# A transformer block in split fp32: VectorE subtracts the low halves of all exponentials, GpSimd none

### Which function is being tuned?

```python
mods = (silu(c) @ ada_w + ada_b)[:, None, :]
m0, m1, m2, m3, m4, m5 = split(mods, 6)
y = layer_norm(x) * (1 + m1) + m0
q, k, v = split_heads(y @ qkv_w + qkv_b)
attn = softmax(q @ k.T / sqrt(36))
x = x + m2 * ((attn @ v) @ out_w + out_b)
y = layer_norm(x) * (1 + m4) + m3
x = x + m5 * (gelu(y @ w1 + b1) @ w2 + b2)
```

### What was edited?

In odd units VectorE's subtraction covers all 1024 columns instead of 512. GpSimd's subtraction, its semaphore, and TensorE's wait for that semaphore are gone. Nothing else is moved.

```diff
@@ GpSimd, for each head
-                pool.wait_ge(ehi_done, b * UN + 2 * h + 2)
-                pool.tensor_tensor(e_lo[:, 1, T:], e_f[:, 1, T:], f32(e_hi[:, 1, T:]), ALU.subtract
-                                   ).then_inc(elo_pool, 1)
@@ VectorE, for each unit
                 dve.wait_ge(ehi_done, n + 1)
-                cols = slice(0, T if unit % 2 else 2 * T)
-                dve.tensor_tensor(e_lo[:, unit % 2, cols], e_f[:, unit % 2, cols], f32(e_hi[:, unit % 2, cols]),
+                dve.tensor_tensor(e_lo[:, unit % 2, :], e_f[:, unit % 2, :], f32(e_hi[:, unit % 2, :]),
                                   ALU.subtract).then_inc(elo_done, 1)
@@ TensorE, product of a unit
                     if part == 1 and kk == 0:
                         pe.wait_ge(elo_done, b * UN + unit + 1)
-                    if part == 1 and kk == 1 and pair == 1:
-                        pe.wait_ge(elo_pool, b * H + h + 1)
```

More of the change, by code:

```diff
@@ L331, in conditioned_block @@
     elo_done = sem("elo_done")
-    elo_pool = sem("elo_pool")
     pv_done = sem("pv_done")
```

### Where does the old version spend its time?

One profiled execution on the slowest core, in us unless ns is written; L12 is line 12 of the kernel. 1 busy time (PEld: TensorE's weight loads), 2 busy tenths in 40 slices (PEclk: granted clock), 3 DMA queues, 4 the chain that ended last, 5 costly groups with the idle time before them and its releaser, 6 DMA issues.

```text
span 2306.2 us, 34637 instructions
## 1 busy us (share of the span) xinstructions
PE 2120.8 (92%) x11708; PEld 1745.8 (76%) x11708; DVE 1164.7 (51%) x1996; ACT 1032.4 (45%) x1338; POOL 463.3 (20%) x429
## 2 busy tenths in 40 slices
PE   5879989889899898998997699999999999999998
PEld 2457757767677577775784389898989898989897
DVE  3377588586775876858758723222222222222211
ACT  2157477475674764756747722323222322222321
POOL 0013324223232242332422500110101010101010
PEclk8999999999999999999999699999999999999999
DMA  8424233333243333323334221202020201011000
GB/s 262 144 71 130 89 116 107 100 108 105 82 137 106 104 102 98 120 95 101 113 111 128 83 83 54 81 1 72 0 72 0 72 0 59 12 32 39 21 32 21
DMA packets 117891, 188.19 MB, mean 82 GB/s; under 512 B 33402, under 2 KB 33402, under 8 KB 117164
## 3 DMA queue, kind: packets, MB, share of 16 engines
q1 hardware_dynamic: 117812, 187.30, 26.1%
HBM read 129.99 MB, written 56.74 MB: 81 GB/s over the span
## 4 chain that ended last, share of the span: by engine, by line
PE 46%; DVE 4%; ACT 2%; issue 1%; DMA 0%; POOL 0%; DVEq 0%; SPq 0%; POOLq 0%; ACTq 0%
PE mm L1197 20%; PE pv L1496 9%; PE scs L1499 6%; PE sct L1499 6%; PE pv L1330 1%; PE mm L1447 1%; DVE rowmax L906 1%; DVE e_lo L1045 1%; PE scs L1244 1%; PE sct L1378 1%; PE mm L1226 1%; PE mm L1355 1%; ACT w_hi L771 0%; DVE xr L1135 0%; DVE c_sb L1132 0%
## 5 line engine op out<-in xcount | busy, mean ns | idle before, releaser
L1121 DVE TENSOR_TENSOR h_lo<-g_f,h_hi 128x512 fp32r<-128x512 f32 x144 | 104.6, 726 | 683.2 <-ACT h_hi L846 683.2
L843 ACT ACTIVATE g_f<-mm,b_sb 128x512 f32<-128x512 f32 x144 | 99.2, 689 | 674.3 <-PE mm L1197 674.3
L906 DVE TENSOR_REDUCE rowmax<-scs 128x1 f32<-128x512 f32 x512 | 338.6, 682 | 89.9 <-PE scs L1244 89.8
L786 ACT ACTIVATE e_f<-sct 128x1024 f32<-128x1024 f32 x256 | 260.5, 1017 | 175.0 <-PE sct L1378 175.0
L638 POOL TENSOR_TENSOR e_lo<-e_f,e_hi 128x512 fp32r<-128x512 f32 x128 | 184.9, 1444 | 665.0 <-ACT e_hi L797 665.0
L1045 DVE TENSOR_TENSOR e_lo<-e_f,e_hi 128x1024 fp32r<-128x1024 f32 (+1 forms) x256 | 287.5, 1123 | 57.9 <-ACT e_hi L797 57.4
L1197 PE MATMUL mm<-z_hi,w_hi 128*128 128x512 f32 x720 | 283.0, 393 | 7.1 <-DVE z_lo L1024 6.5
L1197 PE MATMUL mm<-z_lo,w_hi 128*128 128x512 f32 x720 | 281.8, 391 | 0.0
L1496 PE MATMUL pv<-w_piece,h_hi 128*128 128x256 f32 x1024 | 280.6, 281 | 1.3 <-DVE h_lo L1121 1.3
L1244 PE MATMUL scs<-ks,qs 108*128 108x512 f32 x512 | 211.5, 438 | 68.6 <-DVE rowmax L906 68.6
L797 ACT ACTIVATE e_hi<-e_f 128x1024 fp32r<-128x1024 f32 x256 | 270.8, 1058 | 7.1
(11 more groups left out here) (145 smaller groups left out, 4319.2 us busy)
## 6 DMA issues: line engine op xcount, KB each, us to landing
qk_scr<-dense SPq DMA_DIRECT2D x72, 512.0 KB, 3.1
qs<-qk_scr SPq DMA_DIRECT2D x192, 144.0 KB
ks<-qk_scr SPq DMA_DIRECT2D x192, 144.0 KB
xt<-in_x SPq DMA_DIRECT2D x64, 288.0 KB, 3.7
x<-xt SPq DMA_DIRECT2D x32, 288.0 KB, 2.1
raw_b<-in_w SPq DMA_DIRECT2D x8, 1152.0 KB, 5.3
xn<-x SPq DMA_DIRECT2D x32, 288.0 KB, 6.1
xr<-x SPq DMA_DIRECT2D x32, 288.0 KB, 5.6
```

Of the source, the lines that this page charges most:

```text
L786: act.activation(e_f[:, unit % 2, :].rearrange("p (k t) -> p k t", k=2), sct[:, :, :], ACT.Exp, scale=SCALE).then_inc(sct_free, 1)
L906: dve.tensor_reduce(rowmax[:, t, q * HQ + i:q * HQ + i + 1], scs[:, tile % 2, :], AX_X, ALU.max).then_inc(scs_free, 1)
L1121: dve.tensor_tensor(h_lo[:, j % 2, :], g_f[:, j % 2, :], f32(h_hi[:, j % 2, :]), ALU.subtract).then_inc(s["h_done"], 1)
```

### How fast was the old version?

| | |
|---|---|
| median of 3 runs | 2309.95 us |
| the profiled execution | 2307.99 us |
| its span | 2306.2 us |
| mean granted TensorE clock | 0.969 |
| TensorE busy | 2120.8 us (92%) |
| VectorE busy | 1164.7 us (51%) |
| ScalarE busy | 1032.4 us (45%) |
| GpSimd busy | 463.3 us (20%) |
| low halves of exponentials, VectorE | 256 instructions, 287.5 us |
| low halves of exponentials, GpSimd | 128 instructions, 184.9 us |

### What was predicted before the run?

TensorE was taken as the attention stage's busiest engine (1059 of 1178 us), with VectorE limiting only part. Of VectorE's 33 us of added work, about a ninth, 4 us, would reach the end: 2314 us, range 2305 to 2323 us.

### Faster or slower?

The edit hardly moved the run time (+0.28%).

The kernel after the change takes 2316.12 us (median of 20 runs, 2313.84 to 2320.23), the kernel before 2309.14 us (20 runs, 2304.7 to 2314.61). The ratio is 1.0028, with a 95% interval of 1.002 to 1.0036: 4.6 to 8.3 us slower, 6.5 us at the middle. The profiled execution took 2317.57 us, against 2307.99 us for the one of before, so the two traces differ by more (9.6 us of span) than the medians do.

A forecast was written before the change was run, and what follows sets the result against it.

The forecast's parts named there:

- that 4 us: Attention stage: about a ninth of VectorE's 33 us of added work was expected to reach the end, 4 us more.
- The share of the chain: Attention stage: VectorE holds about 4% of the chain that ended last, some 92 us against 849 us of work.
- the 33 us of added work: VectorE's odd-unit subtractions in attention: (1.22 - 0.963) x 128 = 33 us more work if each takes 1.22 us.
- the units said to hurt most: Attention units whose half-width subtraction took 0.69 us with a maximum behind it: 0.53 us more each.
- units in which TensorE is full: Attention units with 0.6 to 0.9 us of VectorE idle, said to absorb the 0.24 us of growth.
- 1.22 us everywhere in place of 0.963: VectorE's subtraction in odd units: full width takes 1.22 us everywhere, where half width averaged 963 ns.
- GpSimd's relief: Attention: 122 subtractions leave GpSimd; it gives back little, as GpSimd waited for the high half and its end hardly delayed others.
- the strongest way to the other side: Attention: removing GpSimd's slowing of overlapping VectorE instructions wins 6 us, to 2304 us; chance of over 0.2% faster 0.15.

### Why was the prediction nearly right in size and wrong in place?

**The outcome.** Slower by a few us was forecast (2314 us, +4), and the kernel became slower by 6.5 us (ratio 1.0028, 1.002 to 1.0036; 2316.12 us). The direction and the range held, though the chances had been even between a rise of over 0.2% (0.42) and no change (0.43). The reasoning behind the size did not hold, and that 4 us came so near 6.5 is luck: the largest cost was VectorE's wait for a GpSimd instruction, which had no term in the forecast.

**The main cause.** Attention of a sequence goes in 32 units. In each, ScalarE rounds the exponentials to their high half, and VectorE subtracts it to get the low half. The main cause is one of the sixteen odd units, unit 5, behind whose subtraction VectorE computes the last moments (mean and variance) of the next sequence's layer norm. With the change made in that unit alone the kernel took 2319.15 us, a ratio of 1.0029 (1.0016 to 1.0042), as much as with the whole change, though partly through a lower clock (below). With the change everywhere but there it took 2303.84 us, a ratio of 0.9975 (0.9964 to 0.9987): faster than before. The longer subtraction moves the moments back by 0.53 us, and GpSimd's power that turns the variance into the inverse deviation, which had begun 0.19 us before ScalarE finished the high half of unit 6, now begins 0.32 us after it. VectorE's subtraction of unit 6 then has its semaphore before the power begins; GpSimd's instruction ends only after that subtraction, and takes 2.66 us instead of 1.02. VectorE idles 0.92 us for it, and TensorE, which waits for the normalised rows, begins to transpose them 8.50 us after the start of unit 6's high half instead of 7.47 us (means of seven sequences). With the power replaced by a multiplication, which leaves the 0.53 us as they are, the loss was gone (ratio 0.9995, 0.9984 to 1.0005), while the same replacement in the kernel before changed nothing (0.9999, 0.9986 to 1.0012). So the held power costs more than the shift by itself. The traces show the same: with the multiplication the transposes begin at 7.67 us, and units 5 to 8 take 18.66 us, as before the change, where the kernel after takes 19.19 us. The multiplication was itself held until the subtraction was over (1.84 us instead of 0.20), so what it took away is the power's last 0.9 us.

This is not the whole loss. In the traces a sequence grew by 1.02 us within its units: 0.52 us in units 5 to 8, 0.31 in unit 19, 0.23 in unit 28 and 0.18 in unit 0, less 0.30 in unit 11, and small rests. With GpSimd made to wait for VectorE's odd subtractions the power still took 2.66 us in six of seven sequences and units 5 to 8 still 19.20 us, yet the kernel lost only 0.11% (0.02 to 0.2%).

**The clock.** It adds to the difference between the two traces, but it doesn't explain that between the medians. Summed from the clock records of each trace, TensorE's time at half clock was 145 us before, 151 after, 165 with the change in unit 5 alone and 130 with the change everywhere else. Half of each difference is the most that it can cost: 3, 10 and -7.5 us, against 9.6, 12.3 and -4.6 us of span. Between the kernels before and after it moved: three sequence ends that had run at 2.4 GHz behind a 2.1 us wait ran at 1.2 GHz, 5.0 us in all, while the last sequence had 7 us less at half clock. Over all executions the mean granted clock of the kernel after was 0.9684, and that of the kernel before 0.9684 and 0.9673 in the two sets in which its clock is on record; so nothing shows that a lower clock cost the 6.5 us. With the change in unit 5 alone it can have cost up to 5.5 of the 7.5 us (0.9651 against 0.9673), and with the change everywhere else it can have given up to 4.8 of the 5 us (0.9704 against 0.9684). No run isolated the clock. The Trainium skill, page "TensorE: Matmul & The Clock Gate", Part 1, says that a block sets the clock by how busy TensorE has recently been, between these two rates. The traces agree in that they show both rates, and the half clock of the sequence ends right behind the 2.1 us wait. But three ends of the kernel before had the same wait and ran at full clock, so the wait alone doesn't decide.

**The share of the chain was the failed step.** The prediction took VectorE's 4% of the chain that ended last, spread the 33 us of added work evenly over it, and got 4 us. The added work isn't spread: units 9, 15 and 23, whose subtraction grew from 0.69 to 1.23 us, kept their gaps to 0.01 us (3.33 and 3.33, 3.12 and 3.13, 3.16 and 3.15). Those were the units said to hurt most: their subtraction had been short, and a row maximum comes one job behind it. In the one that hurt, moments stand behind. Nor was the smaller growth always absorbed, as was forecast for units in which TensorE is full: where the subtraction of unit 27 grew from 0.99 to 1.22 us, the gap of unit 28 grew by as much, from 3.53 to 3.76 us. Some units became shorter (unit 11 by 0.3 us).

**The price of the instruction.** "1.22 us everywhere in place of 0.963" was right for the odd units. Missed were the even ones: the subtractions together rose by 48 us (287.5 to 335.5), not by 33, since GpSimd, no longer paced by its own part, does its additions earlier and beside them; the one of unit 18 rose from 1.21 to 2.44 us. Making GpSimd wait for VectorE's odd subtraction brought it back to 1.22 us and the kernel to a ratio of 1.0011 (1.0002 to 1.002). So GpSimd's displaced work has a part in the loss, about 0.3 us a sequence in unit 19; the interval of that run touches that of the whole change, so the exact size is open.

**GpSimd's relief.** The forecast said it gives back little, and named contention as the strongest way to the other side. The contention was real: with GpSimd's subtraction gone and VectorE's kept at half width (a quarter of the low halves not computed), the half-width instruction fell to 692 ns, and the kernel took 2290.62 us, a ratio of 0.9908 (0.9889 to 0.9926). Part of that can be the clock, which was higher in these executions (0.972 against 0.968, at most 9 us). One place shows the relief in the kernel after too: VectorE's copy of 128 x 64 elements, which took 1.15 us beside GpSimd's subtraction of unit 7, takes 0.20 us. With unit 5 left as it was, TensorE's transposes began 0.49 us sooner than before the change. That such relief is why the other fifteen units cost nothing on balance is argued, not shown unit by unit. The Trainium skill, page "SBUF — State Buffer", section "SBUF: two separate sides", says that VectorE's instructions with two inputs in SBUF and GpSimd's that read SBUF share one pair of ports, which the one that starts first holds for its whole instruction while the other is blocked. By that, the later of two overlapping instructions is delayed by what is left of the other. The held multiplication, which ended 0.07 us after VectorE's subtraction, agrees that one is blocked. That the first to start gets the pair doesn't show: GpSimd's instruction is recorded as starting 0.57 us before VectorE's and waits for it all the same. And in the kernel before, the power and the same subtraction overlapped by 0.44 us with neither of them longer.

**Open.** Why the order in which ScalarE's high half and GpSimd's power fall decides which engine is held wasn't tried by itself. In the traces of the kernels before and after, of those with unit 5 alone changed or alone undone, of the half-width one and of the one in which GpSimd waits, the power took 2.66 us in the 19 sequences where the high half was over first, and 1.02 us in the 23 others. The multiplication followed the same order: held in all seven sequences of the kernel after, 0.20 us long in all seven of the kernel before.

### What carries over to other kernels?

When an instruction in an in-order queue gets longer, look at what stands behind it each time it occurs, not at the engine's share of the busy time or of the chain: of sixteen places here fifteen cost nothing on balance, and without the other one there was no loss. A short instruction on the neighbouring engine that feeds the next stage can be the real victim, if it now meets a long one of the engine with which it contends. Before such a change is given up, try leaving it out at the one bad place: here that made a 6.5 us loss a gain.

### What did the runs show of the hardware that was not expected?

- GpSimd's instruction on 128 x 4 elements took 1.84 us (multiplication) and 2.66 us (power) instead of 0.20 and 1.02 us when VectorE's 1.20 us subtraction was already released as it began. VectorE's own 1.20 us didn't change.
- The same instruction pair overlapped for 0.44 us without any delay to either (613.19 + 1.02 against 613.77) when VectorE's was released 0.2 us after GpSimd's began.
- VectorE's 1024-column subtraction took 2.44 us beside GpSimd's 576-column instructions, twice its 1.22 us.
- Half a microsecond more or less in one unit of a sequence went with some 20 us more or less of TensorE at half clock over the whole kernel in single traces (145 to 165 us with it added to the kernel before, 151 to 130 us with it taken from the kernel after), and with about 10 us in the means over all executions (151 to 162 us, 146 to 136 us).
- VectorE's copy of 128 x 64 elements, with one input, took 1.15 us beside GpSimd's 128 x 512 subtraction and 0.20 us without it.
